# New order lists for four engines of a twelve-stage block kernel, with the instructions themselves unchanged

**Profile.** One profiled execution on the slowest core, in us unless ns is written; L12 is line 12 of the kernel. 1 busy time (PEld: TensorE's weight loads), 2 busy tenths in 40 slices (PEclk: granted clock), 3 DMA queues, 4 the chain that ended last, 5 costly groups with the idle time before them and its releaser, 6 DMA issues.

```text
span 467.5 us, 8369 instructions; the slowest of 8 cores (460.0 to 467.5 us)
## 1 busy us (share of the span) xinstructions
PE 389.0 (83%) x2884; PEld 310.0 (66%) x2884; DVE 334.1 (71%) x955; ACT 233.1 (50%) x660; POOL 127.2 (27%) x223
## 2 busy tenths in 40 slices
...
GB/s 197 247 1 1 66 37 2 0 2 181 3 0 1 2 1 0 86 1 2 38 223 1 1 1 126 146 1 0 181 1 1 1 1 106 0 3 0 1 1 22
DMA packets 10239, 19.75 MB, mean 42 GB/s; under 512 B 2518, under 2 KB 6646, under 8 KB 9686
## 3 DMA queue, kind: packets, MB, share of 16 engines
...
HBM read 18.95 MB, written 0.26 MB: 41 GB/s over the span
## 4 chain that ended last, share of the span: by engine, by line
PE 58%; DVE 20%; ACT 11%; issue 5%; DMA 2%; POOL 1%; POOLq 1%; ACTq 1%; DVEq 1%; SPq 0%
PE bank L866 5%; PE bank L854 4%; PE bank L855 4%; PE bank L1129 4%; PE bank L1119 4%; PE bank L1216 4%; PE bank L1139 4%; PE bank L615 3%; PE bank L1160 3%; PE bank L1199 3%; PE bank L602 3%; ACT l1a_e L1295 2%; PE bank L632 2%; DMA w_rows<-in_rows 2%; PE bank L1177 2%
## 5 line engine op out<-in xcount | busy, mean ns | idle before, releaser
L899 ACT ACTIVATE l2f_sg<-bank 128x256 f32<-128x256 f32 x32 | 11.6, 382 | 25.7 <-PE bank L855 25.7
L948 DVE TENSOR_TENSOR l2f_h<-l2f_sg,bank 128x256 f32<-128x256 f32 x32 | 12.8, 418 | 15.0 <-ACT l2f_sg L899 14.8
L1295 ACT ACTIVATE l1a_e<-bank,l1a_top 128x128 f32<-128x128 f32 x64 | 18.1, 423 | 4.7 <-DVE l1a_top L1390 4.7
L855 PE MATMUL bank<-l2f_xT,l2f_w_l2f_w 128*128 128x256 f32 x64 | 19.9, 395 | 0.0
L854 PE MATMUL bank<-l2f_xT,l2f_w_l2f_w 128*128 128x256 f32 x64 | 19.7, 391 | 0.0
L866 PEld LDWEIGHTS bank<-l2f_w_l2f_w,l2f_h 128*128 128x128 f32 x128 | 18.3, 195 | 1.9 <-DVE l2f_h L948 0.5
L866 PE MATMUL bank<-l2f_w_l2f_w,l2f_h 128*128 128x128 f32 x128 | 18.8, 279 | 0.4 <-DVE l2f_h L948 0.3
L705 ACT ACTIVATE l2x_e<-l2x_e,l2x_top 128x77 f32<-128x77 f32 x64 | 16.7, 349 | 1.8 <-DVE l2x_top L742 1.7
L1392 DVE TENSOR_TENSOR l3a_w<-bank,w_const 128x512 f32<-128x512 f32 x16 | 10.2, 684 | 9.3 <-PE bank L1160 9.1
L1295 ACT ACTIVATE l1x_e<-bank,l1x_top 128x77 f32<-128x77 f32 x64 | 15.1, 365 | 3.0 <-DVE l1x_top L1390 3.0
L705 ACT ACTIVATE l0x_e<-bank,l0x_top 128x77 f32<-128x77 f32 x64 | 14.6, 357 | 2.9 <-DVE l0x_top L742 2.8
...
## 6 DMA issues: line engine op xcount, KB each, us to landing
...
```

Of the source, the lines that this page charges most:

```text
L855: pe.matmul(pu(c, p)[0:m, :], wu, res.xT[:, p, :], start=True, stop=True).then_inc(hidden_done[p], 1)
L1295: last = act.activation(e[:, p, h, :], scores_in(p, c)[:, h - h0, :], ACT.Exp, bias=top[:, p, h:h + 1])
```

**Timings so far.**

| what | value |
|---|---|
| time, median of 3 runs | 468.32 us (466.66 to 469.42) |
| the profiled execution's span, slowest core (core 2) | 467.5 us |
| spans of the eight cores | 460.0 to 467.5 us |
| mean granted TensorE clock, median of each die | 0.923 and 0.931 |
| TensorE (PE) busy | 389.0 us, 83% |
| VectorE (DVE) busy | 334.1 us, 71% |
| ScalarE (ACT) busy | 233.1 us, 50% |
| GpSimd (POOL) busy | 127.2 us, 27% |
| chain that ended last | PE 58%, DVE 20%, ACT 11%, issue 5%, DMA 2% |

**Task.**

```python
x = _layernorm(x + _L0_attn_ref(x, ...), axis=-1)
x = _layernorm(x + _L0_xattn_ref(x, ctx_1024, mask_BxS2_bf1, ...), axis=-1)
x = _layernorm(x + _L0_ffn_ref(x, ...), axis=-1)        # 8 experts, top 2, and a shared one
x = _layernorm(x + _L1_attn_ref(x, ...), axis=-1)       # windows of 32, ternary weights
x = _layernorm(x + _L1_xattn_ref(x, ctx_1024, ...), axis=-1)
x = _layernorm(x + _L1_ffn_ref(x, ...), axis=-1)        # quantized, gelu
x = _layernorm(x + _L2_attn_ref(x, ...), axis=-1)       # kernelized attention
x = _layernorm(x + _L2_xattn_ref(x, ctx_1024, ctx_1024, fside_Bx16xSxS2_0, ...), axis=-1)
x = _layernorm(x + _L2_ffn_ref(x, ...), axis=-1)        # 8 experts, top 2
x = _layernorm(x + _L3_attn_ref(x, ...), axis=-1)       # linear attention, cumulative
x = _layernorm(x + _L3_xattn_ref(ctx_1024, x, ...), axis=-1)
x = _layernorm(x + _L3_ffn_ref(x, ...), axis=-1)        # ternary weights, quantized
```

**Change tried.** The four lists are replaced. Each has the same names the same number of times (501 for TensorE, 413 for ScalarE, 176 for GpSimd, 592 for VectorE), in another order; each instruction, tile, buffer and wait stays as it was. About half of the steps of TensorE stand at another place in the list, most of them a few places away. The farthest moves on TensorE are some 25 places, among them the last steps of the generators of l1f and l2a, which stood among the steps of l2x and now stand ahead of most of them. On VectorE the first step of l1x on each lane stands about 30 places later.

The diff, cut to the stretches around l1x and l1f:

```diff
--- before.py
+++ after.py
@@ -128,75 +128,69 @@
...
     "tensor": """
...
-        l1x0*3 l1x1 l1x0*3 l1x1*3 l1x0 l1x1 l1x0 l1x1*2 l1x0 l1x1*4 l1f0 l1x1 l1f0 l1x1 l1x0*7 l1f1*2 l1x1*4
-        l1f0 l1x1*3 l1f1 l1f0 l1x0 l1f1 l1f2 l1x1 l1f2 l2a0 l1f3*2 l2a0 l1f2 l2a0 l1f2 l1f3 l2a0 l1f3 l2a0
-        l1f0 l2a0 l2a1 l2x0 l2a1 l1f1 l2x0 l2a1 l2x0 l2a1 l2x0 l2x1 l2a1 l2x0 l2a1 l2x1 l1f2 l2x0 l2x1 l2x0*2
-        l2x1*3 l2x0*2 l2x1 l1f3 l2x0*3 l2x1 l2x0 l2a0 l2x0*5 l2x1*5 l2a1 l2x1 l2x0*2 l2x1*7 l2x0*5 l2x1 l2x0
-        l2x1 l2x0*2 l2x1 l2x0 l2x1*6 l2x0 l2f0*4 l2f1 l2f0*2 l2f1*3 l2f0*2 l2f1*2 l2f0*2 l2f1*2 l2f0*5 l2x1
-        l2f1 l2f0 l2f1 l2f0 l2f1*2 l2f0*4 l2f1 l2f0 l2f1 l2f0 l2f1*2 l2f0*4 l2f1 l2f0 l2f1*3 l2f0 l2f1*2
...
+        l1x0*3 l1x1 l1x0*3 l1x1 l1x0*3 l1x1*3 l1x0*2 l1x1*3 l1x0 l1x1*4 l1f0 l1x1 l1f0 l1x1 l1x0*8 l1f1*2
+        l1x1*7 l1f0 l1f1 l1f0 l1f1 l1f2 l1x1 l1f2 l1f0 l1f1 l2a0 l1f3*2 l2a0 l1f2 l2a0 l1f2 l1f3 l2a0 l1f3
+        l1f2 l1f3 l2a0*2 l2a1 l2x0 l2a1 l2x1 l2x0 l2a1 l2x0 l2a1 l2x0 l2a1 l2a0 l2x0 l2a1*2 l2x0 l2x1*2
+        l2x0*2 l2x1*3 l2x0*3 l2x1*2 l2x0*8 l2x1*5 l2x0*2 l2x1*7 l2x0*2 l2x1 l2x0*3 l2x1*2 l2x0*3 l2x1 l2x0
+        l2x1*6 l2x0 l2x1 l2f0*4 l2f1 l2f0*2 l2f1*3 l2f0 l2f1*2 l2f0*6 l2f1 l2f0 l2f1*6 l2f0*12 l2f1*8 l2f0
+        l2f1 l2f0 l2f1 l2f0*5 l2f1 l2f0 l2f1*8 l3a0 l2f1*2 l2f0 l2f1 l3a0*2 l3a1 l3a0 l3a1 l3a0 l3a1 l3a0
...
     "scalar": """
...
-        l1x1 l1x0*5 l1x1 l1x0*3 l1x1 l1f1 l1x1 l1f1 l1x1*5 l1f0 l1x1*3 l1x0 l1f1 l1x1 l1f2*2 l1f3 l2a0 l1f3
-        l2a0*2 l1f2 l2a0 l1f3 l2a0 l2a1 l1f0 l2x0 l2a1*2 l2x0 l2a1 l2x1 l2a1 l2x1 l1f1 l2x0*5 l1f2 l2x0*3
-        l2x1 l2x0 l1f3 l2x0 l2x1 l2a0 l2x1*3 l2a1 l2x1*3 l2x0 l2x1*2 l2x0*3 l2x1*2 l2x0 l2x1*2 l2x0*3 l2x1
...
+        l1x0 l1x1*3 l1x0*2 l1x1*2 l1x0 l1x1*2 l1x0 l1f0*2 l1x1 l1x0*3 l1x1 l1x0*3 l1x1 l1x0*3 l1x1 l1f1*2
+        l1x1*8 l1f0 l1f1 l1x1 l1f2*2 l2a0 l1f3*2 l1f0 l1f2 l1f1 l1f2 l2a0*3 l1f3*2 l2a0 l2a1 l2x0 l2a1*2
+        l2x0 l2x1 l2a1*2 l2x1 l2x0*8 l2x1 l2x0*2 l2a0 l2a1 l2x1*7 l2x0*2 l2x1*2 l2x0*3 l2x1*4 l2x0*4 l2x1*3
...
     "gpsimd": """
...
-        l1f0 l2x0*2 l1f3 l2x0 l1f1 l1f2 l2x0 l1f3 l2x0 l2a0 l1f2 l1f3 l2x1 l2x0 l2a1 l2a0 l2x0 l2x1 l2x0 l2a1
-        l2x1 l2x0 l2x1*2 l2x0 l2x1 l2x0 l2x1 l2x0 l2x1 l2x0 l2x1 l3a0 l3a1 l2f0*2 l2f1 l3a0 l2f1 l3x0 l3a1
...
+        l1f0 l1x1 l1f0 l1f2 l1f3 l1f1 l1f3 l1f2 l2x0*2 l1f3 l1f2 l1f3*2 l2x0 l1f1 l1f2 l2x0 l1f3 l1f2 l1f3
+        l2a0 l2x0*2 l2x1 l2a0 l2a1*2 l2x0*2 l2x1*2 l2x0*2 l2x1*3 l2x0 l2x1 l2x0*2 l2x1*2 l3a0 l2f0*2 l3a1
...
     "vector": """
...
-        l1x0 l1x1*3 l1a1 l1x1*9 l1x0 l1x1 l1x0*6 l1f0 l1x0 l1f0 l1x0 l1f0*2 l1x0*4 l1x1 l1f0 l1x1*6 l1f1 l1f0
-        l1x1 l1f1 l1x1 l1f0 l1f1 l1f0 l1x1 l1f1 l1x1 l1x0 l1x1 l1f1 l1x0 l1f0 l1x1 l1f1 l1f2 l1f1*2 l1f2 l1f1
-        l1x1 l1f2 l1f0 l1f2 l1x0 l1f1 l1x1*2 l1f3 l1f2 l1f0 l1f1 l1f3*3 l1f2 l1f3 l1f2*2 l1f0 l1f2 l1f3 l2a0
-        l1f3*3 l2a0 l1f2 l2a0 l1f3 l1f2 l1f3 l2a0 l2a1 l2a0 l2x0 l2a1 l2x0 l2a1 l1f1 l2x1 l2x0*2 l2a1 l2x0*2
-        l1f2 l2a1 l2x0 l2x1 l2x0*2 l2x1*5 l2x0 l1f3 l2x1 l2x0*3 l2x1 l2x0*3 l2x1 l2x0 l2x1 l2a0 l2a1 l2x0
...
+        l1a1*8 l1x1 l1a1*3 l1a0*3 l1x1 l1a1*2 l1x0*4 l1a1 l1x0*8 l1x1*2 l1x0 l1x1*11 l1x0*7 l1f0 l1x0 l1f0
+        l1x0 l1f0*2 l1x0*4 l1x1 l1f0 l1x1*3 l1f0 l1x1*3 l1f1 l1x1 l1f0 l1x1 l1f1 l1x1 l1f1 l1f0 l1f1 l1x0
+        l1x1 l1f1 l1x1*2 l1x0 l1f0 l1x0 l1f1 l1f2 l1f1*3 l1f2 l1x1 l1f2*2 l1f0 l1x1*2 l1f1 l1f3 l1f0 l1f2
+        l1f3*3 l1f1 l1f2 l1f3 l1f2*3 l1f3 l2a0 l1f3*3 l1f0 l1f1 l2a0 l1f2 l2a0 l1f3 l1f2 l1f3 l2a0 l2a1 l2a0
+        l2a1 l2x0 l2x1 l2x0 l2a1 l1f2 l1f3 l2x0*2 l2a1 l2x0*2 l2a1 l2x0 l2x1 l2x0*2 l2x1*5 l2a0 l2a1 l2x0*3
...
```

More of the change, by code:

```diff
@@ L130 @@
     "tensor": """
[L131 to L135, removed]
@@ L136 @@
-        l1a1*6 l1a0*2 l1a1 l1a0*5 l1a1 l1a0 l1a1*5 l1x0 l1a1 l1x0*3 l1x1 l1x0 l1x1*2 l1x0 l1a1 l1x0*2 l1x1
-        l1x0*3 l1x1 l1x0*3 l1x1*3 l1x0 l1x1 l1x0 l1x1*2 l1x0 l1x1*4 l1f0 l1x1 l1f0 l1x1 l1x0*7 l1f1*2 l1x1*4
-        l1f0 l1x1*3 l1f1 l1f0 l1x0 l1f1 l1f2 l1x1 l1f2 l2a0 l1f3*2 l2a0 l1f2 l2a0 l1f2 l1f3 l2a0 l1f3 l2a0
-        l1f0 l2a0 l2a1 l2x0 l2a1 l1f1 l2x0 l2a1 l2x0 l2a1 l2x0 l2x1 l2a1 l2x0 l2a1 l2x1 l1f2 l2x0 l2x1 l2x0*2
-        l2x1*3 l2x0*2 l2x1 l1f3 l2x0*3 l2x1 l2x0 l2a0 l2x0*5 l2x1*5 l2a1 l2x1 l2x0*2 l2x1*7 l2x0*5 l2x1 l2x0
@@ L141 @@
-        l2x1 l2x0*2 l2x1 l2x0 l2x1*6 l2x0 l2f0*4 l2f1 l2f0*2 l2f1*3 l2f0*2 l2f1*2 l2f0*2 l2f1*2 l2f0*5 l2x1
-        l2f1 l2f0 l2f1 l2f0 l2f1*2 l2f0*4 l2f1 l2f0 l2f1 l2f0 l2f1*2 l2f0*4 l2f1 l2f0 l2f1*3 l2f0 l2f1*2
-        l2f0*3 l2f1*2 l2f0*2 l2f1*9 l3a0 l2f1 l3a0 l2f0 l3a0 l3a1 l3a0 l3a1 l2f1 l3a0 l3a1 l3a0 l3a1 l3a0
-        l3a1 l3a0*5 l3a1 l3a0 l3a1 l3a0 l3a1*5 l3a0 l3a1 l3a0 l3a1 l3x0 l3x1 l3x0 l3x1 l3a1*2 l3x0*2 l3x1*2
-        l3x0 l3x1 l3x2 l3x0 l3x2 l3x3*2 l3x0 l3x1 l3a0 l3x2*2 l3x0 l3x2 l3x1*2 l3x2 l3x3*2 l3x0*2 l3x3 l3x0
@@ L146 @@
-        l3x2 l3a1 l3x3 l3x2 l3x1 l3x0 l3x1 l3x3*2 l3x2 l3x1 l3x2*2 l3x0 l3x1 l3x3*2 l3x0 l3x2 l3x3 l3x0 l3x1
-        l3x0 l3x1 l3x3 l3x1 l3x2 l3x0 l3x1 l3x2 l3x0 l3x1 l3x2 l3x3 l3x2 l3x3 l3x2 l3x1 l3x3*3 l3f0*2 l3f1
-        l3f2 l3x2 l3f1 l3f3 l3f2 l3f3 l3f0 l3f1 l3f0 l3f2 l3x3 l3f0 l3f1*2 l3f2 l3f3 l3f2 l3f3*2""",
-    "scalar": """
[L150 to L156, removed]
-        l1x1 l1x0*5 l1x1 l1x0*3 l1x1 l1f1 l1x1 l1f1 l1x1*5 l1f0 l1x1*3 l1x0 l1f1 l1x1 l1f2*2 l1f3 l2a0 l1f3
-        l2a0*2 l1f2 l2a0 l1f3 l2a0 l2a1 l1f0 l2x0 l2a1*2 l2x0 l2a1 l2x1 l2a1 l2x1 l1f1 l2x0*5 l1f2 l2x0*3
-        l2x1 l2x0 l1f3 l2x0 l2x1 l2a0 l2x1*3 l2a1 l2x1*3 l2x0 l2x1*2 l2x0*3 l2x1*2 l2x0 l2x1*2 l2x0*3 l2x1
[L160 to L165, removed]
@@ L166 @@
-    "gpsimd": """
[L167 to L170, removed]
-        l1f0 l2x0*2 l1f3 l2x0 l1f1 l1f2 l2x0 l1f3 l2x0 l2a0 l1f2 l1f3 l2x1 l2x0 l2a1 l2a0 l2x0 l2x1 l2x0 l2a1
-        l2x1 l2x0 l2x1*2 l2x0 l2x1 l2x0 l2x1 l2x0 l2x1 l2x0 l2x1 l3a0 l3a1 l2f0*2 l2f1 l3a0 l2f1 l3x0 l3a1
-        l3x0 l3x1 l3a0 l3x2 l3a1 l3x0 l3x3 l3x1 l3x2 l3x3 l3x0 l3x1 l3x2 l3a0 l3x3 l3a1 l3x0 l3x1 l3x0 l3x2
-        l3x1 l3x3 l3x2 l3x3 l3f0 l3x0 l3f1 l3x1 l3f0 l3f2 l3f1 l3f3 l3f2 l3f3 l3f0 l3x2 l3f1 l3f2 l3x3 l3f0
-        l3f3 l3f1 l3f2 l3f3""",
@@ L176 @@
-    "vector": """
[L177 to L183, removed]
-        l1x0 l1x1*3 l1a1 l1x1*9 l1x0 l1x1 l1x0*6 l1f0 l1x0 l1f0 l1x0 l1f0*2 l1x0*4 l1x1 l1f0 l1x1*6 l1f1 l1f0
-        l1x1 l1f1 l1x1 l1f0 l1f1 l1f0 l1x1 l1f1 l1x1 l1x0 l1x1 l1f1 l1x0 l1f0 l1x1 l1f1 l1f2 l1f1*2 l1f2 l1f1
-        l1x1 l1f2 l1f0 l1f2 l1x0 l1f1 l1x1*2 l1f3 l1f2 l1f0 l1f1 l1f3*3 l1f2 l1f3 l1f2*2 l1f0 l1f2 l1f3 l2a0
-        l1f3*3 l2a0 l1f2 l2a0 l1f3 l1f2 l1f3 l2a0 l2a1 l2a0 l2x0 l2a1 l2x0 l2a1 l1f1 l2x1 l2x0*2 l2a1 l2x0*2
-        l1f2 l2a1 l2x0 l2x1 l2x0*2 l2x1*5 l2x0 l1f3 l2x1 l2x0*3 l2x1 l2x0*3 l2x1 l2x0 l2x1 l2a0 l2a1 l2x0
[L189 to L199, removed]
@@ new lines @@
+        l0a0 l0a1 l0a0 l0x0 l0x1 l0a1 l0a0 l0a1 l0a0*2 l0x0 l0a1 l0x0 l0x1 l0a1 l0x0*2 l0x1 l0x0*2 l0x1*3
+        l0a0 l0a1 l0x0*6 l0x1*4 l0x0 l0x1 l0x0 l0x1 l0x0 l0x1*2 l0x0*5 l0x1*4 l0x0 l0x1*2 l0x0*2 l0x1 l0x0*7
+        l0x1*4 l0f0 l0x1*5 l0f0*4 l0f1*3 ternary*2 l0f0*2 l0f1*2 l0f0*2 l0f1*2 l0f0*2 ternary*2 l0f1 ternary
+        l0f0 l0x1 l0f1 l0f0 ternary*4 l0f1*2 l1a0*2 l0f1 l1a0*2 l1a1 l0f1 l1a0 l1a1*3 l1a0*2 l1a1 l1a0*7
+        l1a1 l1a0*2 l1a1*4 l1a0 l1a1*6 l1a0*2 l1a1 l1a0*6 l1a1*6 l1x0 l1a1 l1x0*3 l1x1 l1x0 l1x1*2 l1a1
@@ new lines @@
+        l2f1 l2f0 l2f1 l2f0*5 l2f1 l2f0 l2f1*8 l3a0 l2f1*2 l2f0 l2f1 l3a0*2 l3a1 l3a0 l3a1 l3a0 l3a1 l3a0
+        l3a1 l3a0*2 l3a1 l3a0*4 l3a1 l3a0 l3a1 l3a0 l3a1*5 l3a0 l3a1 l3a0 l3a1 l3x0 l3x1 l3x0 l3x1 l3a1*2
+        l3x0*2 l3x1*2 l3x0 l3x1 l3x2 l3x0 l3x2 l3x3*2 l3x0 l3x1 l3x2*2 l3x0 l3x2 l3x1 l3a0 l3x3*2 l3x1 l3x2
+        l3x3 l3x0*2 l3x2 l3a1 l3x0 l3x3 l3x2 l3x1*2 l3x3 l3x0 l3x3 l3x2 l3x1 l3x2*2 l3x0 l3x1 l3x3 l3x0 l3x3
+        l3x2 l3x3 l3x0 l3x1 l3x0 l3x1 l3x3 l3x1 l3x2 l3x0 l3x1 l3x2 l3x0 l3x1 l3x2 l3x3 l3x2 l3x3 l3x2
@@ new lines @@
+        l3x3*3 l3f0*2 l3f1 l3f2 l3f1 l3f2 l3f3*2 l3x1 l3f0 l3x2 l3x3 l3f0 l3f1 l3f0 l3f2 l3f1 l3f3 l3f1
+        l3f2*2 l3f3*2""",
+    "scalar": """
+        l0a0 l0a1 l0a0*2 l0a1*2 l0x0 l0a0*3 l0a1 l0x0 l0x1 l0a1 l0x1 l0x0 l0a1 l0x0*2 l0x1 l0x0 l0x1*2
+        l0x0*4 l0x1 l0x0 l0x1*2 l0x0 l0x1*3 l0x0*2 l0x1 l0x0*6 l0x1 l0x0 l0x1*2 l0x0*2 l0x1*6 l0f0 l0x1*2
+        l0f0*2 l0f1*2 l0f0 l0f1 l0f0 l0f1 ternary l0f0 ternary*3 l0f1 ternary*4 l0f0 l0f1*2 l1a0*4 l1a1
+        l1a0*3 l1a1 l1a0 l1a1*2 l1a0*2 l1x0 l1a0*2 l1a1 l1a0*3 l1a1 l1a0*2 l1a1*3 l1a0*3 l1a1*4 l1a0 l1a1*2
+        l1a0*2 l1a1*2 l1a0*2 l1a1*4 l1a0*3 l1a1*2 l1a0*4 l1a1 l1a0 l1a1*5 l1a0*2 l1a1*4 l1x0 l1a1*2 l1x0*3
+        l1x1 l1x0*2 l1x1 l1x0*3 l1x1 l1x0*4 l1x1 l1x0*2 l1x1 l1x0 l1x1*3 l1x0 l1x1 l1x0 l1x1 l1x0 l1x1*3
+        l1x0 l1x1*3 l1x0*2 l1x1*2 l1x0 l1x1*2 l1x0 l1f0*2 l1x1 l1x0*3 l1x1 l1x0*3 l1x1 l1x0*3 l1x1 l1f1*2
+        l1x1*8 l1f0 l1f1 l1x1 l1f2*2 l2a0 l1f3*2 l1f0 l1f2 l1f1 l1f2 l2a0*3 l1f3*2 l2a0 l2a1 l2x0 l2a1*2
```

(6 more changed lines are left out.)

24 lines of the change are left out of this document (added).

**After the run.** New time over old: 1.0114, so slower.

The kernel became slower: 472.44 us (median of 4 runs, 472.25 to 473.02) against 467.62 us before (median of 4, 466.66 to 469.42). The ratio is 1.0114, with a 95% interval from 1.0073 to 1.0155, so 4.8 us were lost.

What follows compares the result with a forecast made beforehand. TensorE in the dense stages and latency between them were taken as the bound. Pauses shortened by 2.4 us less 1.5 us of new waits left 0.9 us; with 2.1 us from the clock, 3.0 of 468.3 us, so 465.3 us (459.0 to 472.5).

Steps and rivals of the forecast that it cites:

- No instruction is added, so the change can only move waits: Whole kernel: no instruction is added or dropped, so only waits move; nothing to be had in the dense stretches.
- Small moves take a quarter of three pauses of 9.6 us: TensorE's pauses at l0x's turning of x, l2a's matmuls and l0x's turning of exponentials: perhaps a quarter saved, 2.4 us.
- New waits cost 1.5 us: Elsewhere in the kernel: the small moves open new waits of about the same kind, put at 1.5 us lost.
- The clock from 240 to 270 us rises to 0.77, for 2.1 us: TensorE, 240 to 270 us: if denser order lifts the clock from 0.70, 23.00 us of matmuls shrink by about 2.1 us.
- The wait for l2a's weights stays: At l2a: the 4.2 us wait hangs on l1x's last steps, which stay nearly in place; nothing counted.
- The strongest way to the other side: TensorE waits in one more stretch, clock falls to 0.83: 4.1 us lost, 472.4 us; slower by over 0.5% had chance 0.25.

**Why the prediction was wrong.**

The forecast was 465.3 us, 3.0 us faster; the kernel took 472.44 us, 4.8 us slower. The main cause is the new order of the first stages. With the old order put back from the first step to the middle of l1a the kernel took 468.44 us (0.999 of before), and with the new order there alone 474.69 us (1.0133). Of that stretch, two spots carry most: with 24 of the 1,682 steps back in the old order, 17 of VectorE in l0a and 7 of TensorE at the end of l0f, the new lists took 468.13 us. As a mean over all eight cores and several runs, which is steadier than the slowest core, the change cost 6.4 us, and these 24 steps took it down to 1.5 us.

- **"No instruction is added, so the change can only move waits": half right.** The instruction count is 8369 in both. But instructions took longer too: one subtraction of VectorE 2.30 us instead of 0.81, since it ran beside another engine's operation, and 16 matmuls 2.06 us instead of 1.16, since the clock had fallen. Neither is a wait of TensorE's that the sum could have shortened.
- **"Small moves take a quarter of three pauses of 9.6 us": wrong in sign, and the term of the sum that failed first.** On the slowest core these pauses grew from 4.4, 2.6 and 2.6 to 6.3, 3.4 and 2.7 us, 12.4 us together. (The first was not all at l0x's turning of x, as the prediction reads it: 3.5 of its 4.4 us lay there, and 1.0 us in l2x.) That a pause is large says nothing on whether a new order shortens it. The first one had to be read from VectorE's list: the new order puts the second lane's subtraction ahead of the first lane's sum, and right behind the begin of a GpSimd product of 2.27 us, and the subtraction took 2.30 us. With VectorE's 17 steps back it took 0.86 us, and on every core l0a's first x came 1.5 us earlier, counted from the first lane's subtraction (6.9 us and not 8.3). The diff was looked at only around l1x and l1f.
- **"New waits cost 1.5 us": too small.** l0f's last matmuls moved behind 16 of l1a's. The pauses there went from 1.27 and 0.77 us to 0.89, 1.21 and 0.90 us, and after them the clock fell: from 100 to 110 us it was granted at 0.86 (mean over the cores) instead of 1.00. From l0f's first x to l1a's first x it took 45.0 to 45.1 us on every core instead of 42.9; with the two spots back 43.6 to 43.7 us, and with GpSimd's steps back too 42.8. So TensorE's spot costs 1.4 us and GpSimd's 0.8 us there, beside the 1.5 us in l0a and what l2a and l2x lose. The two spots were not run apart; they are told apart by these marks, as VectorE's lies ahead of l0f's first x and TensorE's behind it. That it is the pauses which brought the clock down is argued: it fell to 0.50 between 104 and 114 us on each of the 24 cores with this order, and on none of the 40 with the old one.
- **"The clock from 240 to 270 us rises to 0.77, for 2.1 us": did not come.** On the slowest core it was 0.76 after and 0.70 before, but these are two different cores; as a mean over the eight it was 0.75 in both kernels. The forecast took one core's low value for the kernel's. From l1x's last write of x to l2a's it was 37.1 us before and 38.0 after. And the clock fell from 285 to 310 us, from 0.91 to 0.76.
- **"The wait for l2a's weights stays": right**, 4.2 and 4.5 us.
- **The strongest way to the other side, a clock that falls in one more stretch, for 472.4 us**, gave the measured time, and part of the mechanism: the clock fell newly from 100 to 110 us. That the number agrees is luck. It was priced at 4.1 us with nothing else beside it, while the new fall cost each core the work of 1.7 us at the full clock, and l0a lost 1.5 us with no part of the clock in it. On the pauses and the clock, the Trainium skill, page TensorE: Matmul & The Clock Gate, section "HAM oscillation — how this bites in real kernels", says that waits between bursts of matmuls, of some 3 to 5 us in its example, drop the clock and that the next burst begins slow. The traces agree in the direction, with 2.06 us for the 16 matmuls that took 1.16; the single pauses ahead of that were shorter, 1.21 and 0.90 us.

The stretch of l2a and l2x is only partly explained. From l1f's last write of x to l2x's last it took 50.1 us where both its order and the start were the old ones, and 51.3 to 54.1 us in every other case: 52.2 with its new order alone, 54.1 with the new start alone, 52.6 with both. So the two costs do not add. That the length goes with the clock is shown. TensorE was idle for 9.1 to 10.1 us of the stretch in all eight kernels, and busy for 40.5 to 45.1 us with the same matmuls. The eight cores with a granted clock of 0.95 in it took 48.8 to 49.1 us, two of them with the new order of l2x and six with the old; five of them are in the kernel before, and the other 56 cores, at 0.91 or less, took 50.0 us or more. So the new order costs little by its waits; it costs by how often the clock falls. The new order has one pause of 3.12 us on every core where the old has several, the longest behind the same releaser 1.13 to 1.16 us; that this brings the falls is likely and not shown. Why a delay of some 3 us at the start brings them too is open: no run delayed the kernel without changing its order. Behind l2f the new order gained 0.8 us, 113.4 us to l3f's last write against 114.2.
